# A graph-attention edge stage whose last two messages per row are added by PE, with padding edges sent to a spare row and weights loaded from ACT's queue

### What does this kernel compute?

```
xn = layernorm(x)
# graph attention: xl and xr are two projections of xn to (n, 4, 64)
msg = xl[src] + xr[dst]
e = einsum('ehd,hd->eh', where(msg > 0, msg, 0.2 * msg), att)
m = segment_max(e, dst)
p = exp(e - m[dst])
denom = segment_sum(p, dst)
out = segment_sum(p[..., None] * xl[src], dst) / denom
# mixing
Q = l2norm(xn @ W_q.T); K = l2norm(xn @ W_k.T); V = xn @ W_v.T
mix = Q * (sum(K * V, axis=0) / n)
x = x + out @ W_up + mix
# feed-forward: a shared expert and one of two routed ones per token
x = x + ffn(layernorm(x))
```

### What does the change do?

The table `xl_tab` gets a spare row whose values are zero and whose four per-head terms are -1e30. Edges that do not belong to a block's node get the index of that row before the gathers start, so `score` adds no penalty. The exponentials are written into the four columns behind each gathered message, so that a sum over 260 columns gives the messages and the denominator together. DVE adds the first eight edges of a row into `opart`; PE multiplies the ninth, the tenth and `opart` by the identity and accumulates them in one PSUM bank, between its other chains; ACT copies the sum to `oo` one row later, and SP stores 260 columns of it. The weights of the feed-forward are issued from ACT's queue: `W_up` and those of the shared expert in row 37, those of the routed experts behind the last row. `DN` and its reduction are gone. The products with K and the scaling of the reloaded `x` stand one row later.

```diff
-    xl_tab = dram("xl_tab", (N, XLW))
+    xl_tab = dram("xl_tab", (N + 1, XLW))
...
-    o_d = dram("o_d", (QC, 128, HID))
+    o_d = dram("o_d", (QC, 128, XLW))
...
+        opart = flat(sq)[:, 0:2 * XLW].rearrange("p (k w) -> p k w", k=2)
...
+        ex = [XL[:, r, :, HID:] for r in range(RING)]
...
-        P_AT = [27 + 5 * e // 4 for e in range(KD)]
+        P_AT = [28 + 5 * e // 4 for e in range(KD)]
...
+            sp.wait_ge(pad_made, 1)
+            sp.dma_start(xl_tab[N:N + 1, :], pad_row[:, :]).then_inc(tabs_stored, 16)
...
             def store_sums(q):
-                sp.wait_ge(sums, q + 1)
+                sp.wait_ge(o_ready, q + 1)
                 sp.dma_start(o_d[q], oo[:, q % 2, :]).then_inc(o_stored[q % 2], 16)
...
-                if q == P_AT[KD - 1] + 1:
-                    sp.wait_ge(p_pe, 2 * KD)
-                    sp.dma_start(wraw[:, :, :], W_up.rearrange("(k p) d -> p k d", p=128)).then_inc(up_here, 16)
-                    sp.dma_start(sw1s, sw1.rearrange("(k p) h -> p k h", p=128)).then_inc(sw_here, 16)
-                    sp.dma_start(sw2s, sw2.rearrange("(k p) d -> p k d", p=128)).then_inc(sw_here, 16)
-                    for e in range(2):
-                        sp.dma_start(w1s[:, e], w1[e].rearrange("(k p) h -> p k h", p=128)).then_inc(w_here, 16)
-                        sp.dma_start(w2s[:, e], w2[e].rearrange("(k p) d -> p k d", p=128)).then_inc(w_here, 16)
...
-                sp.dma_start(RH[:, a:z, 0:HID], o_d[a:z].rearrange("q p f -> p q f")).then_inc(o_here, 16)
+                sp.dma_start(RH[:, a:z, 0:XLW], o_d[a:z].rearrange("q p f -> p q f")).then_inc(o_here, 16)
...
-            pool.wait_ge(tab_here, 16 * QC)
-            pool.wait_ge(tabs_stored, 32 * NB)
+            pool.wait_ge(edges_masked, 1)
+            pool.wait_ge(tabs_stored, 32 * NB + 16)
...
-                a.activation(sc[:, r], sc[:, r], ACT.Exp).then_inc(exps, 1)
+                a.activation(ex[r], sc[:, r], ACT.Exp).then_inc(exps, 1)
                 act.wait_ge(exps, q + 1)
                 for j in range(G):
                     for h in range(H):
                         m = XL[:, r, j, h * DH:h * DH + DH]
-                        last = a.mul(m, m, sc[:, r, j, h:h + 1])
+                        last = a.mul(m, m, ex[r][:, j, h:h + 1])
                 last.then_inc(mul_act, 1)
+
+            def load_weights():
+                act.wait_ge(p_pe, 2 * KD)
+                act.dma_start(wraw[:, :, :], W_up.rearrange("(k p) d -> p k d", p=128)).then_inc(up_here, 16)
+                act.dma_start(sw1s, sw1.rearrange("(k p) h -> p k h", p=128)).then_inc(sw_here, 16)
+                act.dma_start(sw2s, sw2.rearrange("(k p) d -> p k d", p=128)).then_inc(sw_here, 16)
+
+            def load_routed():
+                for e in range(2):
+                    act.dma_start(w1s[:, e], w1[e].rearrange("(k p) h -> p k h", p=128)).then_inc(w_here, 16)
+                    act.dma_start(w2s[:, e], w2[e].rearrange("(k p) d -> p k d", p=128)).then_inc(w_here, 16)
+
+            def take_sum(q):
+                if q >= 2:
+                    act.wait_ge(o_stored[q % 2], 1 + 16 * (q // 2))
+                act.wait_ge(sums, q + 1)
+                a.copy(oo[:, q % 2, :], ps[4][:, 0:XLW]).then_inc(o_ready, 1)
...
                 weigh(q)
+                if q >= 1:
+                    take_sum(q - 1)
...
+                if q == P_AT[KD - 1] + 1:
+                    load_weights()
+            take_sum(QC - 1)
             act.wait_ge(gf_pe, 1)
             for h in range(2):
                 last = a.copy(gf_b[:, 512 * h:512 * h + 512], ps[h][0:PR, :])
             last.then_inc(gf_act, 1)
+            load_routed()
             act.wait_ge(shift_ready, 1)
...
+            v.memset(pad_row[:, 0:HID], 0.0)
+            v.memset(pad_row[:, HID:], -BIG).then_inc(pad_made, 1)
+
+            def mask_edges():
+
+                dve.wait_ge(tab_here, 16 * QC)
+                srcs = TAB[:, :, 0:G]
+                at.link(TT(pen, TAB[:, :, G:2 * G], ngf[:, :, None].to_broadcast([128, QC, G]), ALU.is_equal))
+                at.link(STT(pen, srcs, float(-N), pen, ALU.add, ALU.mult))
+                TS(srcs, pen, float(N), None, ALU.add).then_inc(edges_masked, 1)
...
             next_rows(NB - 2)
+            mask_edges()
             tables(NB - 2)
...
-                at.link(TT(s, s, pen[:, q, :, None].to_broadcast([128, G, H]), ALU.add))
...
             def message(q):
 
-                r = q % RING
-                x = XL[:, r, :, 0:HID]
-                dve.wait_ge(exps, q + 1)
-                at.add(RED(DN[:, q, :], sc[:, r].rearrange("p j h -> p h j"), AXX, ALU.add))
+                x = XL[:, q % RING]
                 if q >= 2:
-                    dve.wait_ge(o_stored[q % 2], 1 + 16 * (q // 2))
+                    dve.wait_ge(sums, q - 1)
                 dve.wait_ge(mul_act, q + 1)
-                RED(oo[:, q % 2, :], x.rearrange("p j f -> p f j"), AXX, ALU.add).then_inc(sums, 1)
+                RED(opart[:, q % 2, :], x[:, 0:G - 2].rearrange("p j f -> p f j"), AXX, ALU.add).then_inc(part_dve, 1)
...
-            at.link(TT(pen, TAB[:, :, G:2 * G], ngf[:, :, None].to_broadcast([128, QC, G]), ALU.not_equal))
-            at.link(TS(pen, pen, -BIG, None, ALU.mult))
...
-                if q == NORM_AT:
+                if q == NORM_AT + 1:
                     inverses(0)
                     for t in range(8):
                         scale_x(t)
-                if q == NORM_AT + 2:
+                if q == NORM_AT + 3:
...
-            TT(RH[:, :, HID:HID + H], DN[:, :, :], FG[:, :, 0:H], ALU.mult)
+            TT(RH[:, :, HID:HID + H], RH[:, :, HID:HID + H], FG[:, :, 0:H], ALU.mult)
...
+            def sum_messages(q):
+
+                if q:
+                    pe.wait_ge(o_ready, q)
+                pe.wait_ge(part_dve, q + 1)
+                chain(ps[4][:, 0:XLW], [(ident[:, :], XL[:, q % RING, G - 1]), (ident[:, :], XL[:, q % RING, G - 2]),
+                                        (ident[:, :], opart[:, q % 2])]).then_inc(sums, 1)
+
             for i in range(4 * T):
                 kind, t, h = kq(i)
                 b, k = t // 2, t % 2
+                for q in range(QC):
+                    if EVAC_AT[i] == q + 2 and (i == 0 or EVAC_AT[i - 1] != q + 2):
+                        sum_messages(q)
...
+                if h == 0:
+                    for q in range(EVAC_AT[4 * T - 1] - 1 if e == 0 else P_AT[e - 1] - 2, P_AT[e] - 2):
+                        sum_messages(q)
...
+            for q in range(P_AT[KD - 1] - 2, GF_AT):
+                sum_messages(q)
...
+            for q in range(GF_AT, QC):
+                sum_messages(q)
```

More of the change, by code:

```diff
@@ L211, in gps_layer @@
         mx = sb("mx", [128, H])
-        oo = sb("oo", [128, 2, HID])
+        oo = sb("oo", [128, 2, XLW])
+        pad_row = sb("pad_row", [1, XLW])
         MR = sb("MR", [128, QC, H])
-        DN = sb("DN", [128, QC, H])
         eps = sb("eps", [128, 1])
@@ L221, in gps_layer @@
         hot = vb[:, :, :].rearrange("p a b -> p (a b)")[:, 0:3 * PR].rearrange("p (k n) -> p k n", k=3)
-        nrm = sb("nrm", [128, ROWS])
         flat = lambda t: t.rearrange("p a b -> p (a b)")
+        opart = flat(sq)[:, 0:2 * XLW].rearrange("p (k w) -> p k w", k=2)
         src_sb = flat(oo[0:PR, :, :])[:, 0:EP].bitcast(i32)
         dst_sb = flat(vb[0:PR, :, :])[:, 0:EP].bitcast(i32)
-        heads = nrm[:, 0:ROWS]
+        heads = arena[:, (T + 2) * D:(T + 2) * D + ROWS]
         heads_i = flat(sq[0:1, :, :])[:, 0:ROWS].bitcast(i32)
@@ L253, in gps_layer @@
         w_pe = sem("w_pe"); w_act = sem("w_act")
-        tab_here = sem("tab_here"); att_act = sem("att_act"); xr_act = sem("xr_act")
+        tab_here = sem("tab_here"); att_act = sem("att_act"); pad_made = sem("pad_made"); edges_masked = sem("edges_masked"); xr_act = sem("xr_act")
         xr_here = [sem(f"xr_here{r}") for r in range(RING)]
         xl_here = [sem(f"xl_here{r}") for r in range(RING)]
-        scores = sem("scores"); exps = sem("exps"); mul_act = sem("mul_act"); sums = sem("sums")
+        scores = sem("scores"); exps = sem("exps"); mul_act = sem("mul_act"); part_dve = sem("part_dve"); sums = sem("sums"); o_ready = sem("o_ready")
         o_stored = [sem("o_stored0"), sem("o_stored1")]
         xb_here = [sem("xb_here0"), sem("xb_here1")]; kq_pe = sem("kq_pe"); kq_act = sem("kq_act"); q_stored = [sem("q_stored0"), sem("q_stored1")]
-        ssq_act = sem("ssq_act"); ssq_dve = sem("ssq_dve"); norm_act = sem("norm_act"); xs_here = [sem("xs_here0"), sem("xs_here1")]
+        ssq_dve = sem("ssq_dve"); norm_act = sem("norm_act"); xs_here = [sem("xs_here0"), sem("xs_here1")]
         xs_dve = sem("xs_dve"); wv_here = [sem("wv_here0"), sem("wv_here1")]; p_pe = sem("p_pe"); p_dve = sem("p_dve")
@@ L271, in gps_layer @@
         ff_small = sem("ff_small"); up_here = sem("up_here"); sw_here = sem("sw_here"); w_here = sem("w_here")
```

(23 more changed lines are left out.)

### What did one profiled run look like?

How to read it: one execution, slowest core, us unless ns; L and a number is a source line. 1 busy time by engine, 2 the same in 40 slices (tenths; PEclk the granted TensorE clock), 3 DMA queues, 4 the chain that set the end, 5 groups by cost and what they waited for, 6 DMA issues and landing times.

```text
span 1378.2 us, 12094 instructions
## 1 busy us (share of the span) xinstructions
PE 987.1 (72%) x2773; PEld 512.1 (37%) x2774; DVE 883.7 (64%) x1018; ACT 600.8 (44%) x2162; POOL 528.1 (38%) x558
## 2 busy tenths in 40 slices
PE   2569486879887892289973100486699999999995
PEld 2458332333333341134431100132455566444442
DVE  3636259999999997899999946344834442112221
ACT  1213138878888789276657743253111011011110
POOL 3172177777777777376676700000000000111110
PEclk9989787999999996589997555555799999999998
DMA  6695344565555468555544775202324321323221
GB/s 179 151 132 179 130 127 113 120 173 135 158 125 165 110 173 202 125 119 137 134 123 117 234 270 186 34 0 61 118 75 120 107 87 46 117 81 121 93 77 46
DMA packets 87319, 172.27 MB, mean 125 GB/s; under 512 B 32163, under 2 KB 49507, under 8 KB 87265
## 3 DMA queue, kind: packets, MB, share of 16 engines
q1 hardware_dynamic: 58353, 91.76, 23.0%
q0 software_dynamic: 28912, 79.90, 22.6%
HBM read 136.62 MB, written 34.98 MB: 125 GB/s over the span
## 4 chain that ended last, share of the span: by engine, by line
DVE 40%; PE 29%; DMA 12%; issue 7%; SPq 4%; ACT 2%; POOL 2%; ACTq 1%; DVEq 0%; POOLq 0%
PE ps L1323 23%; DVE oo L993 9%; DVE arena L976 8%; DVE sc L977 8%; DVE arena L975 7%; PE ps L1457 2%; DMA WT<-in_x_dram 2%; POOL arena L554 2%; DMA arena<-in_L_mix_W_q_dram 2%; DMA xnT_d<-WT 2%; SPq L446 1%; DMA arena<-in_L_mix_W_k_dram 1%; DMA o_d<-oo 1%; DMA arena<-in_x_dram 1%; SPq L358 1%
## 5 line engine op out<-in xcount | busy, mean ns | idle before, releaser
L1323 PE MATMUL ps<-WT,blk 128*125 128x512 f32 (+2 forms) x896 | 392.5, 598 | 81.6 <-ACT ps L701 61.9
L554 POOL DMA_INDIRECT arena<-xl_tab,TAB x420 | 397.5, 946 | 128.0 <-issue 128.0
L690 ACT ACTIVATE arena<-arena,sc 128x64 f32<-128x64 f32 x1680 | 405.6, 333 | 1.4
L1323 PEld LDWEIGHTS ps<-WT,blk 128*125 128x125 f32 (+1 forms) x896 | 174.1, 197 | 290.7 <-issue 226.1
L993 DVE TENSOR_REDUCE oo<-arena 128x256 f32<-128x2560 f32 x42 | 199.7, 4755 | 22.7 <-DMA o_d<-oo 17.5
L565 POOL DMA_INDIRECT arena<-x_d,tok_i x11 | 10.5, 952 | 383.0 <-DVE tok_i L1262 380.0
L1323 PE MATMUL ps<-WT,arena 128*128 (+1 forms) x336 | 149.3, 595 | 3.1 <-ACT arena L757 2.2
L1433 PE MATMUL ps<-WT 125*128 125x512 f32 x256 | 117.3, 613 | 35.4 <-DVE WT L1016 27.1
L975 DVE TENSOR_TENSOR arena<-arena,ps 128x2560 f32<-128x2560 f32 x42 | 118.4, 2818 | 27.2 <-DMA arena<-xl_tab,TAB 27.2
L976 DVE SCALAR_TENSOR_TENSOR arena<-arena,ps 128x2560 f32<-128x2560 f32 x42 | 118.5, 2821 | 1.4
L977 DVE TENSOR_REDUCE sc<-arena 128x40 f32<-128x2560 f32 x42 | 118.4, 2820 | 1.4
(11 more groups left out here) (283 smaller groups left out, 954.5 us busy)
## 6 DMA issues: line engine op xcount, KB each, us to landing
WT<-in_L_ffn_w_dram SPq DMA_DIRECT2D x4, 2048.0 KB, 23.1
arena<-xl_tab,TAB POOLq DMA_INDIRECT x420, 2.8
o_d<-oo SPq DMA_DIRECT2D x42, 128.0 KB, 2.2
arena<-in_x_dram SPq DMA_DIRECT2D x5, 1000.0 KB
xnT_d<-WT SPq DMA_DIRECT2D x5, 1000.0 KB, 10.9
blk<-xnT_d SPq DMA_DIRECT2D x5, 1000.0 KB, 8.3
q_d<-blk SPq DMA_DIRECT2D x10, 448.0 KB
arena<-in_x_dram SPq DMA_DIRECT2D x10, 448.0 KB
```

The source lines that it names most:

```text
L554: g.indirect_dma_start(XL[:, r, j, :], None, xl_tab[:, :], bass.IndirectOffsetOnAxis(TAB[:, q, j:j + 1], 0)).then_inc(xl_here[r], 16)
L690: last = a.mul(m, m, sc[:, r, j, h:h + 1])
L1323: last = mm(out_ap, l, r, start=start and n == 0, stop=stop and n == len(pairs) - 1)
```

### How fast was the old version?

| what | value |
|---|---|
| median of 3 runs | 1373.05 us (1373.01 to 1373.06) |
| the profiled execution's own time | 1379.95 us |
| its span | 1378.2 us |
| PE busy | 987.1 us (72%) |
| DVE busy | 883.7 us (64%) |
| ACT busy | 600.8 us (44%) |
| GpSimd busy | 528.1 us (38%) |
| DMA | 172.27 MB, mean 125 GB/s |
| DVE busy from 300 to 400 us, in the edge stage | 98.32 us |
| ACT, PE and GpSimd busy in the same 100 us | 82.86, 82.47 and 75.62 us |
| mean granted clock of PE | 0.848 of full speed |

### What was expected?

DVE, 98 to 99% busy, bounded the edge stage; after the change the gathers would, at 13.77 us a row. Terms: 28 + 17 - 5 - 12 = 28 us gained, giving 1345 us, range 1324 to 1363 us.

### Faster or slower?

Run time stayed within half a per cent, up by 0.48%.

The changed kernel takes 1380.71 us (median of 5 runs, 1378.13 to 1382.74) against 1373.06 us before: ratio 1.0048, 95% interval 1.0030 to 1.0065. It is slower by half a per cent, where 28 us less had been forecast.

What follows compares the result with a forecast made beforehand.

Steps and rivals of the forecast that it cites:

- The rows go at the gathers' pace: Edge stage: DVE's row shrinks to 13.16 us, gathers still take 13.77 us; about 40 rows gain 28 us.
- The stop behind the weight loads: Edge stage: weight loads leave SP's queue, so the chain's 16.75 us wait at a store of sums goes; 17 us gained.
- PE's and ACT's extra work and DVE's side work: Edge stage: three more PE products and one ACT copy per row, late DVE work not fitting under gathers; 5 us lost.
- The routed weights behind the last row: Tail: 8 MB move beside the sums' reload, issued by ACT before the exponential the factors need; 12 us lost.
- The rival of the prediction: PE sets 24 projection rows at some 14.9 us and ACT's weight issuing costs the tail; near 1385 us, slower 0.06.
- Its other half: Tail, second part of the way to a slower kernel: ACT's issuing of weights costs 25 us; slower 0.06.

### Why was the prediction wrong?

**The main cause.** The rows did get faster: from the first gather to the end of the last message reduction the stretch shrank from 680.1 to 652.2 us. The largest loss, and the main cause of the slower kernel, is that 8 MB of the routed experts' weights moved from inside the stage to the point behind its last row, where the reload of the sums and the trip of the factors through memory end the chain. From the last reduction to the factors it took 50.5 us instead of 27.6, the store of the factors 28.23 instead of 11.94 us, while the DMA engines moved 365 to 404 GB/s until 860 us. With those four loads alone moved behind the factors' reload the kernel took 1362.0 us instead of 1380.7, a ratio of 0.9903 to the kernel before. Two more losses came beside it: the rows with products took 16.2 us more, and the first gather came 8.2 us later. The Trainium skill ("DMA: Bandwidth & Descriptors", section "Issuing engines are not separate DMA queues") says that transfers issued from several engines run on the same 16 DMA engines and interleave, and that another issuing engine saves issue time only. The trace agrees on the sharing: weights issued by ACT, sums and factors issued by SP, and together no more than 404 GB/s in any of these 5 us stretches.

**Step by step, as the prediction had it.**

- *The rows go at the gathers' pace, 13.77 us, and 40 of them give 28 us.* Right for the rows with projections: rows 0 to 23 fell from 14.45 to 13.85 us each, 13.8 us in all, and DVE's reduction took 3.8 to 3.9 us where 3.88 was estimated. Up to row 28 the gain was 26.9 us, more than this term had for these rows, but in good part by luck: the other 13.1 us lie in rows 23 to 28, where before the change DVE had waited 11.66 us for the reloaded `x`, a wait for which the prediction had no term and which was gone when the change scaled `x` one row later. Wrong for the nine rows from 28 to 37: they took 156.2 us, against 140.0 before.
- *The stop behind the weight loads goes away, 17 us.* Right: rows 37 to 41 fell from 70.5 to 54.9 us.
- *PE's and ACT's extra work and DVE's side work cost 5 us.* This is the step that failed inside the stage. It took PE to have idle time in all rows, as it had in those with projections (82 of 100 us busy), and did not look at the product rows. There PE was busy 49.76 of 50 us before the change. As the program has it, PE runs a block of 17.17 us of products in one piece, and the sum of 1.3 us stands between two blocks; ACT waits 8 us at the copy of the sum, and DVE waits for ACT. Four of the nine rows took PE's 18.5 us and one 22.0, where a row had taken about 15.66 us. The price is 19.7 us: with all ten edges added by DVE in those rows alone, on top of the moved weights and the early spare row, rows 28 to 37 fell from 156.6 to 136.9 us and the kernel from a ratio of 0.9858 to 0.9704. The Trainium skill ("TensorE: Matmul & The Clock Gate", section "Step-by-step: what each phase is for") says that matmuls stay in program order and that only weight loads are pulled ahead. The trace agrees: DVE's part was ready at 616.4 us, and the sum began at 618.8 us, when the block in front had ended.
- *The routed weights behind the last row cost 12 us.* The mechanism was named and its size was off: 22.9 us. Of these, 16.3 us are the factors' store, and 6.6 us are its later start, 16.9 us behind the last reduction instead of 10.3. Two things held the start up and ended within half a microsecond of each other. The exponential came late, as ACT was issuing weights for 10 us, and DVE stood 4.0 us at it until 842.3 us; and SP, which issues the store, was itself held until 842.8 us at the issue of the sums' reload, which the chain that ended last shows as the later of the two. With the weights out of the way 2.5 us of the 22.9 were left. The prediction counted the time of issuing and not the 8.39 MB that went through the engines in front of the factors: at about 390 GB/s they alone are 21.5 us, an estimate. The engines were full until about 860 us, and the store landed 12.6 us after that, close to the 11.9 us that it took in all before.
- *Nothing was put down for the spare row.* This step was missing. SP's queue handles its waits in order, and the wait for the spare row stood in front of the store of the transposed rows, behind which all that follows had to queue. DVE made the row only after normalising a block of rows, at 69.7 us, while SP had been free since 62.0. The first gather came 8.2 us later. With the row made as DVE's first work the kernel took 1374.0 instead of 1380.7 us, and the first gather came at 165.2 us.

The sum as measured in the traces: 27.9 us gained in the stage, 8.2 us lost ahead of it and 22.9 us behind it, and 0.8 us gained later: 2.4 us lost, the difference of the two spans. Against the forecast, the stage gave 27.9 us instead of 28 + 17 - 5 = 40, the tail cost 10.9 us more than the 12 put down, and the start cost 8.2 us for which nothing was put down. Any two of these three shortfalls would have left a gain of 5 to 9 us out of the 28; it took all three to turn the direction. With the moved weights and the early spare row together the kernel took 1356.6 us, faster than before by 1.4%.

**The rival of the prediction.** Its strongest way to a slower kernel had PE set the 24 projection rows at 14.9 us. Those rows ran at 13.85 us; PE set the product rows instead. Its other half, 25 us in the tail through ACT, was close in size, but ACT's issuing held the chain for at most 4 of the 22.9 us, and 16.3 us of them are the longer store.

What stays open: why the kernel with the weights moved, the spare row made first and all ten edges of the product rows on DVE (1330.5 us) came out about 6 us better than its rows had promised; how much of the product rows' loss is PE having been full and how much the place of the sums, since a finer placing, inside a block of products instead of between two, wasn't tried; and what the weights would have cost at the same place from SP's queue.

### What carries over to other kernels?

Before work is added to an engine that has idle time, look at its busy share stage by stage, and find the longest piece of its program next to which the new work will stand: the mean share of 72% showed neither that PE was busy 49.76 of 50 us in the product rows nor the 17.17 us block, and the piece decides how long others wait. A transfer that is moved off one critical place lands in another: count its bytes against what the chain needs from the DMA engines there, and put it where the trace shows them idle. A new wait on a queue that works in order delays everything behind it, so a constant should be made as the first thing.

### What did the runs show of the hardware?

PE's granted clock rose where PE's gaps were filled. From 250 to 500 us it was 0.89 to 0.93 of full speed before and 1.00 in every 50 us of the changed kernel, and PE's matmuls of 128x512 between 175 and 500 us fell from 625 to 599 ns in the mean. Before, PE stood 55.8 us in these rows at ACT's evacuations, in gaps of about 6 us, and behind one of them the first weight loads came 0.85 us apart and later ones 0.43 us; after, the sums stand in the gaps. With the sums taken off PE again and all ten edges on DVE, the clock was back at 0.88 to 0.93 and the matmuls at 626 ns. At full clock PE runs at 2.4 GHz, the upper of its two levels; the lower, 1.2 GHz, shows as 0.50 in the stretches in which it had next to nothing to do. So the added sums paid for part of themselves in the projection rows, which the prediction had feared most: 26 ns less for each of some 570 matmuls is an estimated 15 us of PE's time, where the sums themselves took 38 us.
